# Entry of a soft mixture moved into the lanes of the phase before it, its rows normalized without a division, and one more round in the first layer

### Which function is being tuned?

```python
def _layernorm(x, axis=-1, eps=1e-05):
    m = jnp.mean(x, axis=axis, keepdims=True)
    v = jnp.var(x, axis=axis, keepdims=True)
    return (x - m) / jnp.sqrt(v + eps)

def _L0_ffn_ref(x, w_gate, w_up, w_down):
    ...
    h = jax.nn.silu(gate) * up
    return jnp.einsum('bsh,dh->bsd', h, wd)

def _L1_ffn_ref(x, phi, W, b):
    logits = jnp.einsum('bmd,dnp->bmnp', x, phi)
    dispatch = jax.nn.softmax(logits, axis=0)
    combine = jax.nn.softmax(logits.reshape(bsz, m, n * p), axis=-1).reshape(bsz, m, n, p)
    slots = jnp.einsum('bmd,bmnp->bnpd', x, dispatch)
    y = jnp.einsum('bnpd,nde->bnpe', slots, W) + b[None, :, None, :]
    return jnp.einsum('bnpd,bmnp->bmd', y, combine)

x = x + _layernorm(_L0_ffn_ref(_layernorm(x), ...))
x = x + _layernorm(_L1_attn_ref(_layernorm(x), ...))
x = x + _layernorm(_L1_ffn_ref(_layernorm(x), ...))
```

### What was edited?

Five edits. (1) The stage "in2" and its meeting of all engines are gone. Each lane appends its entry work to its own end in the first phase: lane 0 takes groups 0 to 4, lanes 1 to 3 one group each (5, 6, 7). (2) The loads of phi and of the first four weight quarters are issued once lane 3 is past certain matmuls, and not after all engines have met. (3) At the mixture's end LS becomes 1e-5 times LS squared instead of its reciprocal; the rows are not scaled by it, and it is added to their variance where 1e-5 was added before. (4) VectorE's statistics of the next group are placed before the scaling and adding of a group. (5) In the first layer's feed-forward (l0f), the transposes and their copy come one round after the normalization, and all later steps of the lane one round later.

The helpers dve_norm, dve_stats, act_norm, pool_norm_shift and pe_tr4 stand in the code above.

```diff
--- before.py
+++ after.py
@@ -232,7 +232,7 @@
 
 
 
-        def dve_norm(dve, c, k, src, dst):
+        def dve_norm(dve, c, k, src, dst, eps=None):
             r = c.r
             dve.wait_ge(c.D)
             for i in range(4):
@@ -243,7 +243,12 @@
                 ins.then_inc(*c.D.inc())
             mv = r[:, 24:32].rearrange("p (i c) -> p i c", c=2)
             dve.wait_ge(c.D)
-            dve.e.tensor_scalar(r[:, 36:40], mv[:, :, 1], 1e-5, None, ALU.add).then_inc(*c.D.inc((k, "var")))
+            if eps is None:
+                ins = dve.e.tensor_scalar(r[:, 36:40], mv[:, :, 1], 1e-5, None, ALU.add)
+            else:
+                ins = dve.e.tensor_tensor(r[:, 36:40].rearrange("p (b m) -> p b m", m=2),
+                                          mv[:, :, 1].rearrange("p (b m) -> p b m", m=2), eps, ALU.add)
+            ins.then_inc(*c.D.inc((k, "var")))
             yield
             dve.wait_ge(c.G, (k, "rstd"))
             for i in range(4):
@@ -277,8 +282,8 @@
             if end:
                 yield
 
-        def dve_post(dve, c, k, X, Y):
-            yield from dve_norm(dve, c, k, Y, Y)
+        def dve_post(dve, c, k, X, Y, eps=None):
+            yield from dve_norm(dve, c, k, Y, Y, eps)
             dve.wait_ge(c.D)
             dve.e.tensor_tensor(X, X, Y, ALU.add).then_inc(*c.D.inc((k, "x")))
 
@@ -703,6 +708,7 @@
             yield
             k = (g, "l0f")
             yield
+            yield
             pe.wait_ge(c.A, (k, "normed", 3))
             pe_tr4(pe, c, k, XN, 0, c.A)
             yield
@@ -1056,7 +1064,7 @@
             yield from idle(4)
             yield from pool_norm(pool, c, (g, "l0ap"))
             yield from pool_norm_shift(pool, c, (g, "l0f"))
-            yield from idle(4)
+            yield from idle(5)
             yield from pool_norm(pool, c, (g, "l0fp"))
             yield from pool_norm(pool, c, (g, "z"))
             pool.e.memset(v["VH"], 0.0).then_inc(*c.G.inc())
@@ -1821,6 +1829,37 @@
             yield from pool_norm_shift(pool, c, k)
             yield
 
+        def pe_entry(pe, c, groups):
+            for g in groups:
+                k = ("in2", g)
+                yield
+                yield
+                pe.wait_ge(c.A, (k, "normed", 3))
+                pe_tr4(pe, c, k, ZX[:, 4 * g:4 * g + 4, :], 0, c.A)
+
+        def act_entry(act, c, groups):
+            for g in groups:
+                k = ("in2", g)
+                yield
+                act.wait_ge(DD[0], ((4, "l1p"), "x"))
+                act_norm(act, c, k, XG[g], ZX[:, 4 * g:4 * g + 4, :])
+                yield
+                act_copy(act, c, k, XTA[:, 512 * g:512 * g + 512], c.ps[0][:, :], "tr", "xT")
+
+        def dve_entry(dve, c, groups):
+            for n, g in enumerate(groups):
+                if n:
+                    dve.wait_ge(c.A, (("in2", groups[n - 1]), "normed", 3))
+                dve.wait_ge(DD[g % 4], ((g, "l1p"), "x"))
+                dve_stats(dve, c, ("in2", g), XG[g])
+                yield
+                yield
+
+        def pool_entry(pool, c, groups):
+            for g in groups:
+                yield from pool_norm_shift(pool, c, ("in2", g))
+                yield
+
         def pe_logits(pe, banks, c, q, mt, gs=range(4)):
             k = ("smoe", q)
             pe.wait_dma(got_phi)
@@ -2104,11 +2143,8 @@
         def dve_out(dve, c, g):
             dve.wait_ge(DD[LANES], "rls")
             YG = YF.rearrange("p b m e -> p (b m) e")[:, 4 * g:4 * g + 4, :]
-            for i in range(4):
-                t = 4 * g + i
-                dve.e.tensor_scalar(YG[:, i, :], YG[:, i, :], LS[:, t % 2, t // 2:t // 2 + 1], None, ALU.mult).then_inc(
-                    *c.D.inc())
-            yield from dve_post(dve, c, (g, "so"), XG[g], YG)
+            eps = LS.rearrange("p m b -> p b m")[:, 2 * g:2 * g + 2, :]
+            yield from dve_post(dve, c, (g, "so"), XG[g], YG, eps)
 
         def pool_out(pool, c, g):
             yield from pool_norm(pool, c, (g, "so"))
@@ -2397,7 +2433,7 @@
         def run_in(make, eng, ph, zx, xta, ls=None):
             run_lanes(lambda e, c, g: make(e, c, (ph, g), g, zx, xta), eng, 1, ls)
 
-        def phase1(eng, ls, l0, l1):
+        def phase1(eng, ls, l0, l1, entry):
 
             def lane(c):
                 for half in range(2):
@@ -2405,6 +2441,7 @@
                     yield from l0(eng, c, g)
                     for i in range(4):
                         yield from l1(eng, c, g, i)
+                yield from entry(eng, c, (0, 1, 2, 3, 4) if c.n == 0 else (4 + c.n,))
 
             together([lane(c) for c in ls], start=START1)
 
@@ -2434,13 +2471,9 @@
                 if ka == ("l2", 0):
                     pe_taps_back(pe, banks)
 
-            phase1(pe, lanes1(banks), pe_l0, pe_l1)
+            phase1(pe, lanes1(banks), pe_l0, pe_l1, pe_entry)
             ended(PD, "p1")
             sync_all(pe, "p1")
-            banks = Banks()
-            run_in(pe_in, pe, "in2", ZX, XTA, lanes(banks))
-            ended(PD, "p2in")
-            sync_all(pe, "p2in")
             banks = Banks()
             for h in range(17):
                 pe_half(pe, banks, chains(), h)
@@ -2472,12 +2505,9 @@
                 if ka == ("l2", 0):
                     act_taps_back(act)
 
-            phase1(act, lanes1(), act_l0, act_l1)
+            phase1(act, lanes1(), act_l0, act_l1, act_entry)
             ended(AD, "p1")
             sync_all(act, "p1")
-            run_in(act_in, act, "in2", ZX, XTA)
-            ended(AD, "p2in")
-            sync_all(act, "p2in")
             act_smoe(act, chains())
             ended(AD, "p2")
             sync_all(act, "p2")
@@ -2506,19 +2536,21 @@
             def attend(ka, quads, nb, nw):
                 dve_attend(dve, ka, quads, nb, nw, dve_out_later(dve, lanes()) if ka == ("l2", 0) else iter(()))
 
-            phase1(dve, lanes1(), dve_l0, dve_l1)
+            phase1(dve, lanes1(), dve_l0, dve_l1, dve_entry)
             ended(DD, "p1")
             sync_all(dve, "p1")
-            run_in(dve_in, dve, "in2", ZX, XTA)
-            ended(DD, "p2in")
-            sync_all(dve, "p2in")
             dve_smoe(dve, chains())
             for mt in range(2):
                 dve.wait_ge(GD[1], (("smoe", 15), mt, "ls"))
-            dve.e.reciprocal(LS, LS).then_inc(*DD[LANES].inc("rls"))
+            dve.e.scalar_tensor_tensor(LS, LS, 1e-5, LS, ALU.mult, ALU.mult).then_inc(*DD[LANES].inc("rls"))
             for c in chains():
                 dve.wait_ge(c.D)
-            together([dve_out(dve, c, c.n) for c in lanes()], 1)
+            outs = [dve_out(dve, c, c.n) for c in lanes()]
+            next(outs[0])
+            for n in range(4):
+                if n < 3:
+                    next(outs[n + 1])
+                next(outs[n], None)
             ended(DD, "p2")
             sync_all(dve, "p2")
             phase3(dve, lanes(), dve_l2_in, dve_mid, dve_l3_out, attend)
@@ -2535,12 +2567,9 @@
         def pool_program(e):
             pool = Engine(e)
             pool.e.memset(M1[:, :], 0.0)
-            phase1(pool, lanes1(), pool_l0, pool_l1)
+            phase1(pool, lanes1(), pool_l0, pool_l1, pool_entry)
             ended(GD, "p1")
             sync_all(pool, "p1")
-            run_in(pool_in, pool, "in2", ZX, XTA)
-            ended(GD, "p2in")
-            sync_all(pool, "p2in")
             for h in range(16):
                 pool_half(pool, chains(), h)
             together([pool_out(pool, c, c.n) for c in lanes()], 1)
@@ -2584,10 +2613,12 @@
             e.dma_start(wAB[:, 320:NA], wa[:, 320:NA]).then_inc(got_wa, 16)
             for g in range(4, 8):
                 load_x(g)
-            sync_all(sp, "p1")
+            sp.wait_ge(PD[3], ((("l1", 1, 1), 3), "k_pe"))
             e.dma_start(phi, wb[:, 0:2048]).then_inc(got_phi, 16)
+            sp.wait_ge(PD[3], ((7, 2, "mlp"), "sum"))
             for q in range(4):
                 load_w(q)
+            sync_all(sp, "p1")
             e.dma_start(wCs[:, :], wc).then_inc(got_wc, 16)
             for q in range(4, 16):
                 sp.wait_ge(PD[q % 2], (("smoe", q - 4), "W", 3))
```

### What did one profiled run look like?

How to read it: one execution, slowest core, us unless ns; L and a number is a source line. 1 busy time by engine, 2 the same in 40 slices (tenths; PEclk the granted TensorE clock), 3 DMA queues, 4 the chain that set the end, 5 groups by cost and what they waited for, 6 DMA issues and landing times.

```text
span 3508.2 us, 75846 instructions
## 1 busy us (share of the span) xinstructions
PE 2871.1 (82%) x31896; PEld 2297.6 (65%) x31896; DVE 2264.1 (65%) x5990; ACT 1847.5 (53%) x4106; POOL 474.3 (14%) x535
## 2 busy tenths in 40 slices
PE   5788887788888668888885879997888899786895
PEld 3566665466666457777774667876767688575474
DVE  4766656665666489888887755457575634764527
ACT  3566665456666468777774444344544433454232
POOL 1110101210000132222221101120010211002000
PEclk8899998889999789988997899997999999797897
DMA  2000000000000100000001000010010000101000
GB/s 93 1 2 1 1 2 1 1 1 1 2 1 1 52 7 7 7 7 7 7 1 43 20 3 25 1 49 2 3 49 3 25 1 14 37 3 49 1 1 25
DMA packets 16997, 48.95 MB, mean 14 GB/s; under 512 B 1168, under 2 KB 9616, under 8 KB 14096
## 3 DMA queue, kind: packets, MB, share of 16 engines
q1 hardware_dynamic: 16656, 44.10, 3.6%
HBM read 41.99 MB, written 2.10 MB: 13 GB/s over the span
## 4 chain that ended last, share of the span: by engine, by line
PE 53%; DVE 32%; ACT 10%; issue 3%; POOL 1%; DMA 0%; DVEq 0%; SPq 0%; POOLq 0%; ACTq 0%
PE ps L324 7%; DVE LN L2009 5%; PE ps L315 5%; PE ps L1887 3%; PE ps L1349 3%; PE ps L381 3%; PE ps L468 3%; DVE M L484 2%; PE ps L289 2%; DVE LN L2022 2%; PE ps L1360 2%; DVE RS L239 2%; ACT LN L263 2%; PE ps L1831 2%; ACT LN L297 1%
## 5 line engine op out<-in xcount | busy, mean ns | idle before, releaser
L297 ACT COPY LN<-ps 128x512 f32<-128x512 f32 (+4 forms) x560 | 287.2, 550 | 295.8 <-PE ps L289 63.0
L276 POOL TENSOR_TENSOR RS<-RS,MISC 128x4 f32<-128x4 f32 x184 | 188.8, 1026 | 1499.1 <-DVE RS L258 793.3
L484 DVE TENSOR_REDUCE M<-ps 128x6 f32<-128x768 f32 x256 | 241.5, 955 | 132.6 <-PE ps L468 93.8
L289 PE MATMUL ps<-cons,LN 128*128 128x128 f32 x672 | 127.4, 329 | 185.3 <-ACT LN L263 91.5
L289 PEld LDWEIGHTS ps<-cons,LN 128*128 128x128 f32 x672 | 90.9, 166 | 228.8 <-ACT LN L263 82.0
L2009 DVE TENSOR_TENSOR LN<-LN 128x1024 f32<-128x1024 f32 (+2 forms) x192 | 219.9, 1145 | 27.9 <-ACT LN L297 16.2
L381 PE MATMUL ps<-LN 32*128 32x256 f32 x1024 | 188.2, 441 | 54.5 <-DVE LN L520 31.6
L315 PE MATMUL ps<-LN,wAB 128*128 128x512 f32 x384 | 202.5, 660 | 15.5 <-DVE LN L952 15.5
L1887 PE MATMUL ps<-LN,wAB 128*128 128x128 f32 x1024 | 153.0, 313 | 73.8 <-ACT LN L297 73.3
L628 DVE TENSOR_REDUCE M<-ps 128x12 f32<-128x1536 f32 x64 | 112.4, 1757 | 150.4 <-PE ps L371 150.4
L384 PE MATMUL ps<-LN 32*128 32x256 f32 x1024 | 202.4, 474 | 4.3 <-DVE M L484 4.3
(11 more groups left out here) (361 smaller groups left out, 7395.0 us busy)
## 6 DMA issues: line engine op xcount, KB each, us to landing
LN<-frame SPq DMA_DIRECT2D x16, 1024.0 KB, 4.9
wAB<-wb SPq DMA_DIRECT2D x16, 256.0 KB, 2.7
LN<-frame SPq DMA_DIRECT2D x8, 512.0 KB, 3.5
LN<-wd SPq DMA_DIRECT2D x8, 512.0 KB, 6.4
wAB<-wa SPq DMA_DIRECT2D x1, 3840.0 KB, 16.4
wCs<-wc SPq DMA_DIRECT2D x1, 2336.0 KB, 10.6
XA<-xin SPq DMA_DIRECT2D x8, 256.0 KB, 7.9
y<-XA SPq DMA_DIRECT2D x8, 256.0 KB, 2.3
```

Source lines behind the costliest of these rows:

```text
L276: pool.e.tensor_tensor(c.r[:, 40:44], c.r[:, 36:40], mhalf, ALU.pow).then_inc(*c.G.inc((k, "rstd")))
L289: ins = pe.e.transpose(ps[:, n * 128:(n + 1) * 128], src[:, n, :], ident)
L297: act.e.copy(dst, ps).then_inc(*c.A.inc(named(k, done)))
L484: return dve.e.tensor_reduce(cols[:, 2 - 2 * h:4 - 2 * h, :, q.at], src, X_AX, ALU.max, negate=True)
```

### What were the times without the change?

| | before |
|---|---|
| median of 3 executions | 3525.11 us (3517.16 to 3526.27) |
| profiled execution, its own time | 3510.2 us |
| its span in the trace | 3508.2 us |
| mean granted TensorE clock | 0.899 |
| TensorE matmul busy | 2871.1 us (82%) |
| VectorE busy | 2264.1 us (65%) |
| ScalarE busy | 1847.5 us (53%) |
| GpSimd busy | 474.3 us (14%) |
| chain that ended last | TensorE 53%, VectorE 32%, ScalarE 10%, issue 3%, GpSimd 1% |

### What was predicted before the run?

It took two serial places to bound the kernel: entry work after the last lane, and VectorE alone at the mixture's end. 16 - 3 + 7.5 + 2 + 2 = 24.5 us, from 3525.1 to about 3500.5; range 3482 to 3515.

### What happened to the run time?

The edit saved 1.2% of the run time.

| | before | after |
|---|---|---|
| median | 3521.14 us (3508.48 to 3526.27, 4 runs) | 3472.04 us (3466.67 to 3482.61, 4 runs) |
| ratio | | 0.9875, 95% interval 0.9852 to 0.9899 |
| span of the profiled execution | 3508.2 us | 3473.0 us |
| mean granted TensorE clock | 0.899 | 0.905 |

The kernel became faster by 1.25%, about 44 us (36 to 52 by the interval). The two profiled executions differ by 35.2 us in span; both lie in the range of their own kernel's runs.

What follows compares the result with a forecast made beforehand.

Steps and rivals of the forecast that it cites:

- The extra round: First layer's feed-forward: removes ScalarE's 1.2 us wait for transposes in eight places, lengthens lanes by two rounds; 2 us gained, least certain.
- The rival that lanes would meet in a worse order: First phase: shifted rounds lose 5 us more in each of eight first-layer groups, ending about 3540 us; slower given 0.04.
- The entry: End of first phase: groups 0 to 6 pass earlier, about 16 us saved; lane 0's five groups delay other lanes, 3 us.
- The mixture's end: VectorE alone over four groups: without scaling and the wait for GpSimd's power, 20.6 us become about 13.2; 7.5 us saved.
- The four later groups: Mixture groups under an attention stage: they lose 3.5 us of VectorE work, counted as 2 us saved.

### Why was the prediction partly right and wrong on the size?

The forecast was faster, 3500 us with a range of 3482 to 3515, as a sum of 24.5 us. The kernel took 3472.04 us, ratio 0.9875, about 44 us less. The direction held and two large terms were near; one term was too small by a factor of ten, and it holds almost all of the miss.

**The main cause.** Two halves of like size make the gain. The extra round between normalization and transposes in the first layer, alone in the kernel before, gave ratio 0.9941, 21 us. The kernel after without that round had 0.9930, 25 us, which is the entry work moved into the lanes and the mixture's new end.

**The extra round was put at 2 us and is worth 21.** The prediction priced it by ScalarE's side, a wait of 1.2 us in eight places for the transposes that it has just fed, less something for lanes that are two rounds longer. What mattered was TensorE's side of the same step. Each engine's program takes one step of every live lane per round, lane by lane. With normalization and transposes in one round, TensorE came to the transposes while VectorE, GpSimd and ScalarE were still at the chain ahead of them, and the products of the next lane stood behind, ready or not. The timelines at the first such place show it; the row of VectorE writes the input of the next lane's scores (L680). Before:

```profile
37.92 1.16 PE L671 MATMUL ps<-wCs,LN 128*128 128x128 f32 x8
41.08 0.67 DVE L867 TENSOR_SCALAR LN<-ps 32x512 f32<-32x512 f32 x1
44.26 1.12 PE L289 MATMUL ps<-cons,LN 128*128 128x128 f32 x4 [5.18 <-ACT LN L263]
45.30 3.78 PE L680 MATMUL ps<-LN 32*128 32x256 f32 x8
```

After:

```profile
37.70 1.16 PE L676 MATMUL ps<-wCs,LN 128*128 128x128 f32 x8
41.75 3.78 PE L685 MATMUL ps<-LN 32*128 32x256 f32 x8 [2.90 <-DVE LN L873]
45.46 1.11 PE L294 MATMUL ps<-cons,LN 128*128 128x128 f32 x4
```

Before, TensorE is idle for 5.18 us, then transposes, then makes the other lane's scores (3.78 us), whose input had been written at 41.75, 3.55 us before they started. After, the scores start at 41.75, as soon as their own input is there (a wait of 2.90 us), and the transposes follow without a wait. Over the first phase TensorE's wait for ScalarE's normalization was 53.7 us in 16 times, and with the extra round alone 27.6 us in 8. The row could be read beforehand: the page of the kernel before puts 91.5 us of TensorE's idle time ahead of its transposes down to this normalization, over the whole kernel. The step that failed was to price a same-round hand-over by the short wait of the feeding engine and not by the long wait of the engine that is fed.

That the wait, and not the new meeting of lanes, is the cause rests on three runs. With the same extra round placed so that normalization and transposes stay in one round, the wait was 53.4 us and the ratio 1.0012. Three more powers of GpSimd, put into the chain ahead of the normalization, cost the kernel without the extra round 25 us and raised its wait by 19.1 us; with the extra round they cost about 9 us and raised the wait by 2.0. The Trainium skill says in "Perfetto Trace Analysis", section "Tensor Engine Instruction (MATMUL, LD_WEIGHTS)", that TensorE's queue has limited reorder, as it can pull weight loads ahead of matmuls in flight, and that ScalarE, VectorE and GpSimd keep strict order. By that rule a ready product does not pass a waiting transpose, and the traces agree, with the 3.55 us above.

**The rival that lanes would meet in a worse order did not come.** The prediction gave it 3540 us. The extra round placed behind transposes and copy, the nearest test of it, cost 4 us. Normalizing one round earlier instead of transposing one later did cost 18 us: ScalarE's wait for GpSimd grew by 39.5 us (97.6 to 137.1), and TensorE's for the normalization from 53.7 to 59.9 us.

**In the traces much of the gain stands as clock.** The rows give the two stretches of the first phase in which the first layer runs: start and end, length, TensorE busy, weight loads, VectorE, ScalarE and GpSimd busy (all us), then the granted clock and two figures of the transfers. Before:

```profile
0.00:236.83 236.83, 170.28 (x1312) 116.73 (x1313) 141.41 (x476) 117.06 (x227) 36.94 (x59) 0.86 0.10 35
544.98:786.88 241.90, 188.85 (x1481) 133.81 (x1482) 158.56 (x552) 131.02 (x241) 42.79 (x60) 0.87 0.00 1
```

After:

```profile
0.00:231.93 231.93, 169.79 (x1312) 117.08 (x1313) 140.44 (x476) 116.97 (x227) 36.20 (x59) 0.86 0.10 36
540.34:770.83 230.49, 177.05 (x1481) 124.92 (x1482) 158.22 (x552) 131.14 (x242) 42.15 (x60) 0.90 0.00 1
```

In the second stretch 11.4 us went, and all of it is busy time: the same 1481 products were busy for 11.8 us less, while the mean granted clock rose from 0.87 to 0.90, so more of them ran at 2.4 GHz instead of 1.2. The wait for the normalization fell there from 24.4 to 12.4 us, yet TensorE was idle as long in sum (53.1 and 53.4 us), as other waits of up to 4.4 us took the place of those that went. This is no chance of one execution: the stretch took 241.9 us at 0.87 in the kernel before and in the kernel after without the extra round, and 230.5 us at 0.90 in the kernel after and in the kernel before with that round alone. In the first stretch the idle time fell instead, from 66.6 to 62.1 us (59.9 with the extra round alone). The Trainium skill states in "TensorE: Matmul & The Clock Gate", section "Part 1: The HAM clock gate", that the clock is set by how busy TensorE has been of late. The stretch agrees in that the clock differs while the work is the same, but which idle pieces held it down is not shown.

That the wait also costs time without the clock is seen where the chain was made longer by three powers and no round added: the second stretch grew by 10.4 us (252.3 against 241.9), with 11.2 us more idle time of TensorE and 0.9 us less busy time, at 0.86 against 0.87. So both ways are real; how the 21 us of the extra round divide between them is not shown.

**The entry was put at 16 us saved and 3 us paid.** It saved 16.8 us behind the last lane, 23.8 down to 6.95. It cost 4.6 us at the end of the lanes with the extra round and 8.4 without, each from one profiled execution of either kernel. The weights were no limit: they are issued about 98 us before use.

**The mixture's end was put at 7.5 us.** It saved 8.7: the groups follow at 3.01 us, not the 3.2 to 3.3 assumed, where they took 5.14 before. No run parts the scaling that went (0.87 us in each group) from the wait for GpSimd (1.12 us) that the new order hides. The four later groups, put at 2 us, gave little: VectorE has 3.1 us less work in that stage, but from the mixture's end to a mark in the next phase (GpSimd's first power of its middle stage) it is 209.1 us before and 208.3 after. So little of that work was on the path, as far as one execution of each shows.

**What stays open.** For the entry and the end together, in the kernel after without the extra round, the traces give 17 us (16.8 and 8.7 saved, 8.4 paid), and 25 us (20 to 30) were measured, so some 8 us are not explained. The four runs of that kernel had mean granted clocks of 0.899 to 0.902, those of the kernel before beside it 0.894 to 0.899; no run parts the clock from the rest.

### What carries over to other kernels?

Where several independent streams are woven into one fixed program per engine, look at each hand-over that sits in the same round for the giver and the taker. Read the wait of the taker, since ready work of other streams stands behind it (with the empty round the taker's wait fell by 26.1 us in eight places, and the giver's was 1.2 us a place). One empty round there can pay although it lengthens every stream (21 us here). Where the empty round stands matters: put behind both steps it gave nothing, and with the first step moved one round earlier instead, the engine that does that step waited 39.5 us more and the kernel took 18 us more. A meeting of all engines followed by a short chain over many groups can be moved beside the streams that still run; here 16.8 of 23.8 us went, less the 4.6 to 8.4 us that the work cost beside the last streams.

### What did the runs show of the hardware?

The kernel before and the kernel after without the extra round have the same instructions up to the entry work at the end of the first phase. In the one execution of each that was profiled, the one took 236.8 us for the first stretch and the other 245.0. TensorE's busy time for the same 1312 products was 170.28 and 179.03 us, at granted clocks of 0.86 and 0.83; VectorE's was the same within 0.5 us. The next stretches agreed within 0.3 us (241.9 and 241.9 us for the second first-layer stretch). So one profiled execution of this kernel can be off by 8 us in its first stretch from the clock alone, more than several of the terms above. The 4.9 to 5.7 us by which the first stretch is shorter with the extra round are inside this spread; the 11.4 us of the second stretch are not, as two pairs of kernels gave it alike.
